# Two attentions of a four-layer kernel: preparation steps of the next group moved by a unit or two

**Profiler page.** How to read it: one execution, slowest core, us unless ns; L and a number is a source line. 1 busy time by engine, 2 the same in 40 slices (tenths; PEclk the granted TensorE clock), 3 DMA queues, 4 the chain that set the end, 5 groups by cost and what they waited for, 6 DMA issues and landing times.

```text
span 554.3 us, 9983 instructions
## 1 busy us (share of the span) xinstructions
PE 437.8 (79%) x3466; PEld 343.7 (62%) x3466; DVE 406.6 (73%) x1133; ACT 328.9 (59%) x745; POOL 140.5 (25%) x134
## 2 busy tenths in 40 slices
PE   3589898897679793766877868897868998999687
PEld 2456666674457582544655656565757787888677
DVE  3668777778748888758778778784798888983653
ACT  7578888899233143755966866964626527348130
POOL 3010101004221213223132132010553634526400
PEclk9699999998689896687997997999889999999798
DMA  6611121121000000010110100110000000000000
GB/s 201 207 29 49 30 58 41 39 43 35 21 2 1 0 21 19 20 38 21 40 39 19 40 21 20 39 40 2 0 2 0 1 2 20 1 19 2 1 20 19
DMA packets 24528, 16.88 MB, mean 30 GB/s; under 512 B 4128, under 2 KB 22176, under 8 KB 24352
## 3 DMA queue, kind: packets, MB, share of 16 engines
q1 hardware_dynamic: 24480, 16.26, 11.5%
HBM read 6.82 MB, written 1.05 MB: 14 GB/s over the span
## 4 chain that ended last, share of the span: by engine, by line
PE 40%; DVE 34%; ACT 16%; issue 8%; POOL 1%; DVEq 0%; ACTq 0%; POOLq 0%
PE bank L727 5%; PE bank L934 4%; PE bank L742 3%; DVE negm L1349 3%; PE bank L771 3%; PE bank L756 3%; ACT P L1046 3%; DVE XH L1230 2%; PE bank L754 2%; PE bank L780 2%; PE bank L878 2%; DVE TH L1648 2%; PE bank L713 2%; ACT KT L1034 2%; PE bank L880 2%
## 5 line engine op out<-in xcount | busy, mean ns | idle before, releaser
L1349 DVE TENSOR_REDUCE negm<-bank 128x4 bf16<-128x512 f32 x128 | 86.6, 687 | 16.6 <-PE bank L742 15.0
L1046 ACT ACTIVATE P<-bank 128x512 f32<-128x512 f32 x128 | 77.4, 605 | 22.5 <-PE bank L756 21.2
L742 PE MATMUL bank<-KD,QT 128*128 128x512 f32 x128 | 65.9, 527 | 16.6 <-DVE negm L1349 10.0
L727 PE MATMUL bank<-ident,QK 128*128 128x128 f32 x256 | 42.6, 321 | 37.0 <-DVE QK L1241 23.0
L756 PE MATMUL bank<-QD,KT 128*128 128x512 f32 x128 | 64.1, 501 | 0.0
L727 PEld LDWEIGHTS bank<-ident,QK 128*128 128x128 f32 x256 | 35.6, 167 | 45.0 <-DVE QK L1241 27.0
L754 PE MATMUL bank<-MT,sel 128*128 128x128 bf16 x512 | 52.9, 228 | 1.8 <-DVE MT L1358 1.8
L878 PE MATMUL bank<-wqkv_hi,QK 128*128 128x384 f32 x128 | 48.2, 377 | 3.5 <-DVE wide L1530 3.1
L584 POOL TENSOR_TENSOR rstd<-vpe,mhalf 128x4 f32<-128x4 f32 x16 | 16.2, 1013 | 133.7 <-DVE vpe L1224 133.7
L754 PEld LDWEIGHTS bank<-MT,sel 128*128 128x128 bf16 x512 | 31.1, 101 | 22.6 <-issue 16.2
L879 PE MATMUL bank<-wqkv_lo,QK 128*128 128x384 f32 x128 | 45.1, 352 | 0.0
(11 more groups left out here) (198 smaller groups left out, 1050.0 us busy)
## 6 DMA issues: line engine op xcount, KB each, us to landing
QD<-QT SPq DMA_DIRECT2D x128, 64.0 KB, 2.1
CT<-ctx_dram SPq DMA_DIRECT2D x8, 256.0 KB, 3.1
wide<-wqkv_dram SPq DMA_DIRECT2D x1, 1536.0 KB, 6.3
X<-x_dram SPq DMA_DIRECT2D x4, 256.0 KB, 5.3
out_dram<-X SPq DMA_DIRECT2D x4, 256.0 KB, 2.0
wmo<-wmo_dram SPq DMA_DIRECT2D x1, 512.0 KB, 6.9
wkv<-wkv_dram SPq DMA_DIRECT2D x2, 128.0 KB, 3.6
HT<-wg_dram SPq DMA_DIRECT2D x1, 192.0 KB, 5.5
```

The costliest lines, as they stand in the source:

```text
L727: i = nc.tensor.transpose(bank[SIDE[w]][:, t * S:(t + 1) * S], QK4[:, s, w, 4 * t:4 * t + 4].rearrange("p h a d -> p (h a d)"), ident[:])
L742: nc.tensor.matmul(bank[S_BANK[n % 2]][:], QT[:, s, t, :], KD[:, s % 2, t].rearrange("p j k -> p (j k)"), start=True, stop=True).then_inc( ...
L1046: nc.scalar.activation(P[:, n % PRING, :], bank[ST_BANK[n % 2]][:], ACT.Exp, scale=SCORE_SCALE)\
L1349: V_.tensor_reduce(negm[:, s, 4 * t:4 * t + 4], bank[S_BANK[n % 2]][:].rearrange("p (j k) -> p j k", j=4), AX, ALU.max, negate=True).then_ ...
```

**Timings so far.**

| | before |
|---|---|
| median of 3 runs | 555.64 us (554.12 to 560.83) |
| profiled execution, its own time | 556.37 us |
| its span | 554.3 us |
| granted TensorE clock, mean | 0.911 |
| TensorE busy | 437.8 us (79%) |
| VectorE busy | 406.6 us (73%) |
| ScalarE busy | 328.9 us (59%) |
| GpSimd busy | 140.5 us (25%) |
| chain that ended last | PE 40%, DVE 34%, ACT 16%, issue 8% |

**Task.**

```python
# first attention: x is normed, y is the context
q, k, v = heads(x @ Wq.T), heads(y @ Wk.T), heads(y @ Wv.T)
o = softmax(q @ k.T / sqrt(8)) @ v
x = x + merge(o) @ Wo.T

# second attention
q, k, v = heads(x @ q_w.T + q_b), *heads(y @ kv_w.T + kv_b)
q = layernorm(q, qn_w, qn_b)      # over the 8 numbers of a head
k = layernorm(k, kn_w, kn_b)
q = rope(q) / sqrt(8)
o = softmax(q @ k.T) @ v
x = x + merge(o) @ out_w.T + out_b
```

**Modification.** In the first attention the statistics and the norm of the groups after the second come one unit sooner, the first two QKV products one unit later, and the first two turns with their copies one unit later. In the second attention the split and the turns come one or two units later, with the rest of the head norm; group 0 (`FIRST`) keeps its numbers there. `SECOND` (group 1) takes over all of `WHEN` but the norm and the products.

```diff
--- before.py
+++ after.py
@@ -430,17 +430,18 @@
 
 
 
-        WHEN = ({"stats": -5, "var": -5, "xh": -3, "xt": -1, "project": (2, 3, 4, 5), "lo": (2, 3, 4, 5),
-                 "turn": (6, 10, 14, 17), "move1": (6, 10, 14, 17), "move2": (7, 11, 15, 18), "move3": (8, 12, 16, 18)},
+        WHEN = ({"stats": -6, "var": -6, "xh": -4, "xt": -1, "project": (3, 4, 4, 5), "lo": (3, 4, 4, 5),
+                 "turn": (7, 11, 14, 17), "move1": (7, 11, 14, 17), "move2": (8, 12, 15, 18), "move3": (9, 12, 16, 18)},
                 {"stats": -5, "var": -5, "xh": -3, "xt": -1, "project": (2, 3, 3, 4), "sum": (3, 3, 4, 4), "newton": 5,
-                 "scale_k": 5, "scale_q": 5, "rope1": 5, "rope2": 5, "hi": (5, 8, 10, 12), "lo": (5, 9, 11, 13), "rest1": 6,
-                 "rest2": 7, "turn": (6, 10, 13, 16), "move_q": (6, 10, 13, 16), "move1": (6, 10, 13, 16), "move2": (7, 11, 14, 17), "move3": (8, 12, 15, 17)})
+                 "scale_k": 5, "scale_q": 5, "rope1": 5, "rope2": 5, "hi": (7, 9, 11, 13), "lo": (7, 10, 12, 14), "rest1": 7,
+                 "rest2": 8, "turn": (8, 11, 14, 17), "move_q": (8, 11, 14, 17), "move1": (8, 11, 14, 17),
+                 "move2": (8, 12, 15, 17), "move3": (9, 12, 15, 18)})
 
         EARLY_NORM = (0, 1,)
         OWN = dict(stats=0, var=0, xh=1, xt=2)
         FIRST = (dict(WHEN[0], **OWN, project=(2, 3, 4, 7), lo=(2, 3, 4, 7), turn=(6, 13, 16, 18), move1=(6, 13, 16, 18),
                       move2=(6, 13, 16, 18), move3=(6, 13, 16, 18)),
-                 dict(WHEN[1], **OWN, lo=(5, 8, 15, 15), turn=(6, 13, 16, 18), move_q=(6, 13, 16, 18), move1=(6, 13, 16, 18),
+                 dict(WHEN[1], **OWN, rest1=6, rest2=7, lo=(5, 8, 15, 15), turn=(6, 13, 16, 18), move_q=(6, 13, 16, 18), move1=(6, 13, 16, 18),
                       move2=(6, 13, 16, 18), move3=(6, 13, 16, 18), hi=(5, 8, 15, 15)))
 
         SOON = dict(stats=-1, var=-1, xh=0, xt=1)
```

**Outcome.** Run time went up by 0.51%.

The changed kernel took 560.48 us in the median of 20 runs, against 556.90 us for the kernel before, also over 20 runs. The ratio is 1.0051, with a 95% interval of 1.0033 to 1.0070. So it is slower by half a per cent, about 2.8 us by that ratio (the two medians lie 3.6 us apart), where 547.6 us was forecast. The profiled execution took 560.84 us, its span is 558.8 us.

The account below looks back on a forecast made before the run. TensorE was taken to set the pace, nearly full in the first attention, held by waits in the second. 555.6 - 9 - 1.5 + 3 - 0.5 = 547.6 us, range 540 to 555.5.

Parts of the forecast that it names:

- a gain of 0 to 1 us: First attention: TensorE is busy 27.05 of 30 us at full clock, so reordering wins little, 0 to 1 us.
- 3 us off each of three waits: Second attention, groups 1 to 3: TensorE's long wait for the low half before the first turn shrinks by 3 us each.
- the 9 us: Second attention: total expected from shortening three long waits before first turns, 3 us each.
- The 1.5 us from the clock: Second attention: first turns leave the low clock, up to 0.9 us back a turn, say 1.5 us in all.
- 3 us back: Second attention: score delays by VectorE, 5.3 us in the stretch, may grow as rest1 and rest2 fall closer; costs 3 us.
- The prediction's way to a slower time, 561 us: Second attention: two units between turn 0 and next scores too few; later turns add about 2 us in three groups.

**Why the prediction was wrong.**

**The main cause of the measured loss is the first attention, where the forecast had a gain of 0 to 1 us.** The prediction reasoned that TensorE is busy 27.05 of 30 us there at full clock, so that a new order can win little. That is true, but it says nothing of what a new order can lose. With the first attention's table alone changed the kernel took 563.28 us, 0.9% over before (0.54 to 1.26%); with the second attention's table alone 556.58 us, a ratio of 1.0011 (0.9985 to 1.0036). A turn is the eight transposes of one sequence on TensorE. Between the fourth turn and the sixteenth, which stand at the same units in these kernels, the first attention takes 93.16 us before, 95.90 us with the whole change and 95.95 us with its own table alone. With its turns put back it is 94.77 us, with its QKV products put back 94.72 us, so each costs about 1.15 us; the whole kernels went from 1.0051 of before to 1.0029 and 1.0026.

- The products: in the last two groups the first product and its low half (what the rounded high half leaves of q and k, made by VectorE) come one unit later, and the third product, which takes the same bank, does not. It waits 1.01 us until the low half is made. With the products put back each of these two groups is 0.6 us shorter.
- The turns: one unit later, they leave ScalarE one unit less for the four key copies that it shares with the exponentials. (A key copy moves transposed keys out of the bank for the scores.) In the last group the last copy ends at 115.71 us, the first score that needs it starts at 115.80 after 0.94 us of waiting, twice in the group. That costs 1.33 us there. In the two groups before it the same waits only took the place of others and cost nothing. The prediction named this danger for the second attention and did not look for it in the first.

**"3 us off each of three waits" was the second step that failed.** The prediction expected TensorE's waits before the first turn of each group of the second attention to shrink, and the time with them. The waits went, and by more than that: TensorE's time waiting for the low half fell from 18.1 to 2.8 us. But 12.7 us before the transposes of the attention output `ON` and 6.7 us before scores came in their place. The second attention takes 152.63 us before and 152.50 us after; in three more kernels with its new table it takes 151.94 to 152.24 us. So 0.1 to 0.7 us of the 9 us reached its end. What the prediction took for slack of TensorE was VectorE's list: the Newton step (the inverse square root of the head norm), both rotations and the maxima of the scores. In group 2 this is the kernel after, from the Newton step (L1288 to L1291) on:

```profile
291.09 0.29 DVE L1288 TENSOR_TENSOR ha<-hv,hy 128x128 f32<-128x128 f32 x1
...
294.20 0.29 DVE L1327 TENSOR_TENSOR wide<-T,ropeC 128x128 f32<-128x128 f32 x1
294.41 0.84 DVE L1359 STREAM_TRANSPOSE MT<-negm 32x32 bf16<-32x32 bf16 x4
295.28 0.69 DVE L1350 TENSOR_REDUCE negm<-bank 128x4 bf16<-128x512 f32 x1
295.89 0.25 DVE L1366 RECIPROCAL osum<-bank 128x16 f32<-128x16 f32 x1
296.17 0.29 DVE L1368 TENSOR_TENSOR ON<-bank,osum 128x128 f32<-128x128 f32 x1
...
296.52 0.47 PE L786 MATMUL bank<-ident,ON 128*128 128x128 f32 x1 [3.43 <-DVE ON L1368]
...
307.19 0.98 PE L728 MATMUL bank<-ident,QK 128*128 128x128 f32 x7 [0.59 <-DVE QK L1242]
```

The reader should see that TensorE, freed from the turn, goes on, and then stands 3.43 us before the transpose of `ON`, which waits its turn on VectorE behind the same rotation. From the Newton step to the second turn, groups take 15.55, 15.69 and 15.56 us before and 16.25, 16.10 and 16.11 us after. In group 2 the list has lost 1.3 us of pauses (2.2 us before, 0.9 after) but VectorE is busy 14.67 us in it instead of 13.03: because the second low half stands one unit later, one more maximum (0.69), one more set of mask transposes (0.84) and one more `ON` (0.54) now come ahead of it. Then come 2.0 us of waiting for the key copies of that turn.

That VectorE's list sets when the second turn comes is borne out by the kernel with part of q's rotation left out: the turn came 0.9 to 1.1 us sooner in each group. ScalarE's list is as strict. The Trainium skill, "PSUM — Partial Sum Buffer", section "Engine vs sequencer instructions", says that the queues of ScalarE, VectorE and GpSimd are strictly first in, first out. The traces agree: with the second sequence's split and turn one unit sooner, ScalarE stood 4.69 us at a step whose input was late. The key copies behind it had to wait too, though their turn was over for the last 3.0 us of that time, and the kernel took 570.19 us.

**The 1.5 us from the clock did not come.** The first turn still runs at the low clock (1.97 us), and just ahead of it a pause of 3.43 us has taken the place of the one of 5.26 us. The mean granted clock from the second attention's first exponential to its last is 0.89 before and after.

**"3 us back" from delays of the scores missed in its kind.** The prediction let TensorE's waits for VectorE's maxima grow. They vanished (5.3 to 0.5 us), and waits for ScalarE's key copies took their place (6.7 us that the profile calls issue, 2.02 us of it in each of three groups).

**The prediction's way to a slower time, 561 us, came near the measured 560.48 us by luck.** It was that in the second attention the turns stand too near to their scores: a long wait behind the first turn, and 2 us behind later ones. The waits of 2.02 us behind the second turns are there, in three groups. But the kernel with the second attention's table alone has them too, and takes 556.58 us. The loss is in the first attention. The sum also started from 555.6 us, the median of three runs, where 20 runs give 556.90.

What stays open: why the first attention's table alone measured 5 us more than before and not 3 (the whole change 2.8). The stretch behind the second attention, which no kernel here changes, alone differs by -2.1 to +2.7 us from before between the profiled executions. Open are also the last 0.43 of the 2.74 us, which the norm's earlier steps or an interplay of the edits must hold, and what the second attention would gain if the clock did not change. One pair of kernels bears on that. With part of the rotation left out, one group ran at the same mean clock as with the whole change (0.88 from the second turn to the fourth) and was 0.9 us shorter. The two groups in which the clock was 0.88 and 0.87 instead of 1.00 there lost 1.44 and 1.01 us in that stretch, and the kernel took 559.96 us.

**What to carry to other kernels.**

A wait that a reordering takes away is worth something only if the engine that ends it gets done sooner; where that engine works a list with hardly a pause, the waiting engine just stops at the next thing on the same list. Before moving a step, write down what stands ahead of it and behind it on every engine's list, and how many units lie between its output and the first use: here one unit less cost 1.3 us in one group of three, in a stage that looked full and safe. A new wait is not yet a loss: in the other two groups the same waits only replaced others. To place a small change of the time, measure the distance between two instructions that keep their places in both kernels; it told 0.1 us where whole runs of the same kernel differ by several. Where the clock differs between the two, compare stretches of equal mean clock first.

**What was not expected of the hardware.**

- The execution repeats to within 0.1 us in a stage where the granted clock stays at its high level: 93.16 us between the same two turns in two kernels with the same first attention, and 95.90 to 95.97 us in four kernels that share the changed one. Whole runs of the kernel before scatter from 553.23 to 560.83 us, and between the traces the stretches with low clock differ.
- Equal waits did not mean equal clocks, even within one kernel. With the whole change TensorE waited 2.02 us for the key copy in groups 1 and 2 and was busy 0.98 of the 3 us ahead of its end in both. In group 1 the clock stayed at 1.00 for the 3.4 us that followed, which held 40 matmuls; in group 2 it was 0.51, and they held 15. With part of the rotation left out TensorE was busy 0.97 us ahead of it, and the clock fell in all three groups (0.51, 0.58 and 0.64 over the 3.4 us).
- A low clock behind such a wait is what the wait can cost beyond itself: the stretch from the second turn to the fourth took 12.82 us at a clock of 1.00 and 14.26 us at a mean of 0.88, with the same 114 matmuls. The level behind these means is in rows the lower of the two that the Trainium skill, "TensorE: Matmul & The Clock Gate", section "What's actually happening", names (1.2 and 2.4 GHz); the eight transposes of a turn, 1.06 us at one and 1.97 us at the other, agree with it.
